# Attention inside a four-layer kernel: how the row maxima are made, where their banks lie, and what sets the order

## The chip, the cores and the metric

The kernel runs on one core of a Trainium2 chip. The metric is device time in microseconds (us) of one execution, as the median of several runs. The engines are named as the profile names them: PE (TensorE, matrix products), PEld (its weight loads), DVE (VectorE), ACT (ScalarE), POOL (GpSimd), SP (SyncE, which issues DMAs). Matrix products write to PSUM, eight banks of 512 fp32 columns on 128 partitions.

## What is computed

The reference chains four layers over x of shape (2, 2048, 256): a state-space layer, a product-key layer, causal attention, and a mixture of eight experts. The two that the change touches, cut to what matters (8 product-key heads with 32 + 32 keys, `DTK` 4; 16 attention heads of 16; `eh` is the gate of the chosen experts):

```python
q0 = _l2norm(q[..., :HALF])
q1 = _l2norm(q[..., HALF:])
...
s0 = jnp.einsum('bshq,kq->bshk', q0, k0)
s1 = jnp.einsum('bshq,kq->bshk', q1, k1)
ts0, ti0 = jax.lax.top_k(s0, DTK)
ts1, ti1 = jax.lax.top_k(s1, DTK)
comb_s = (ts0[..., :, None] + ts1[..., None, :]).reshape(B, S, H, DTK * DTK)
...
w = jax.nn.softmax(top_s, axis=-1)
...
out = jnp.einsum('bshko,bshk->bso', up, eh * w)
...
Q, K = _rope_pair(Q, K)
...
scores = jnp.einsum('bhqd,bhkd->bhqk', Q, K)
causal = jnp.triu(jnp.ones((n, n), dtype=bool), k=1)
scores = jnp.where(causal, -jnp.inf, scores)
attn = jax.nn.softmax(scores / jnp.sqrt(jnp.float32(HEAD_DIM)), axis=-1)
ctx = jnp.einsum('bhqk,bhkd->bhqd', attn, V)
ctx = ctx.transpose(0, 2, 1, 3).reshape(bsz, n, d)
return ctx @ Wo + bo
```

## The kernel before

The layers are stages that run one after another on all engines. The change touches three of them.

**Product keys** (`product_keys`) handle 16 pairs of token tiles. Per pair DVE scales the 1024 scores of two tiles by the inverse norms (`scale`), marks the four best of each 32 (`Search`), masks and sums the exponentials (which ACT makes), and writes `a0` and `last_w`. POOL then makes, per tile, the product table `prod` of 8 heads x 256 experts (L884) and adds one column (L890). PE sums the 8 heads while it turns the tile (L792: 8 products into one bank), DVE multiplies by the gates, PE applies the up-projection (L801). PE also makes the queries and the gates' inputs for later tiles (L751).

**Route** computes places for the experts and has SP load the first attention group (L1309, L1310) once the split rows are stored.

**Attention** has 8 groups (2 batches x 4 groups of 4 heads). Queries and keys are fp32 values split into three bf16 parts; six products of parts (6 x 16 = 96 rows, `MROW`) give the scores. Row 96 of the queries holds minus the row's maximum and row 96 of the keys holds ones, so that the score product (L1634, 97 rows) subtracts the maximum. An item is a block of 512 queries of a group (four items per group, `qt` 0 to 3, with 4, 8, 12 and 16 key tiles); a round is two groups, and four rounds are run.

For the maxima, PE computes the scores transposed (L1608, queries on partitions, up to 512 keys, 96 rows of the array), adds a mask on the diagonal (L1611), and DVE reduces them (L1761). A unit is one PSUM bank: one head at 512 or 384 keys, two heads at 256, four at 128; two banks rotate. When an item is done, DVE negates its maxima (L1773), PE turns them into a row (L1619), ACT copies it to `mrow` (L1719), and POOL's `place` issues four DMAs into row 96 of the queries (L1573). A step is one key tile of an item: two pairs of score products (L1634, with the mask at L1637 on the diagonal), two exponentials on ACT (L1711), and the value product (L1648), which uses the array as four strips of 32 columns, one for each head. At the end of an item ACT copies the sums (L1739), PE turns them (L1659), and DVE divides (L1781, L1784). Rows and turned sums share one bank (`pR`).

The order is written by `attention_timeline`: maxima are spread over the steps by their widths, two items ahead, with a fixed `STEP_COST`. The maxima of three items (`AHEAD`) come before the first scores. Then one body of the order runs in a hardware loop three times and once more as the last round. SP loads the operands of a group in one go as soon as the group before in its slot is done (L1309).

## Time and profile before

| | us |
|---|---|
| median of 3 runs | 2242.19 |
| lowest and highest | 2239.13, 2246.89 |
| the profiled execution | 2248.1 |
| its span, first to last instruction | 2246.3 |

The profile is one execution. Its times are counted from the span's start. A row of the timeline gives start and duration of an instruction, or of several of a kind with their count, then the idle time of the engine just before and what ended it. "issue" is idle time that ended with nothing that the profile shows. Durations of matrix products overlap, so the cost of one is read from its start to the start of the next. PE's granted clock is given as a share of 2.4 GHz.

### The profile page before, as it was taken

Reading aid. Unit: us, or ns where it says so; the run is one execution under the profiler, and the core shown is the slowest. Engines: PE = TensorE matmul, PEld = TensorE weight load, DVE = VectorE, ACT = ScalarE, POOL = GpSimd, SP = SyncE. Lnnn points to the kernel's source line nnn. Section 1 sums busy time; section 2 is a strip of 40 time slices with the busy share of each in tenths; the row PEclk is TensorE's granted clock in tenths of the full one; section 3 lists DMA queues with packets and bytes.
Section 4 is the critical chain, followed back from the end, with each engine's and each line's share of the span. In section 5 each row is a group of like instructions: output and inputs, shape, how many; then the busy total and the mean of one; then the engine's idle time right before and its main releaser. Section 6 shows DMA issues by size and latency. Waiting matters only on the chain. (4 is left out here: it accounts for less than half of the span.)

```text
span 2246.3 us, 34134 instructions
## 1 busy us (share of the span) xinstructions
PE 1986.5 (88%) x10814; PEld 1055.6 (47%) x10814; DVE 1438.7 (64%) x4001; ACT 925.6 (41%) x1172; POOL 429.7 (19%) x404
## 2 busy tenths in 40 slices
PE   4989997999976753899997999799999999899997
PEld 3445554677764431233332333233333334677776
DVE  7467884788885964778775777578777870211111
ACT  3013432433312340166664656456666666212221
POOL 4000000344443556000000101000000005222221
PEclk8899999999988985599998999799999999999999
DMA  4200000000003459001304050401304002523220
GB/s 141 95 0 0 0 0 0 1 1 1 1 1 133 128 151 204 1 1 20 49 8 61 1 67 2 68 1 19 50 8 60 1 1 101 182 87 114 105 87 14
DMA packets 65506, 110.44 MB, mean 49 GB/s; under 512 B 13848, under 2 KB 48926, under 8 KB 62544
## 3 DMA queue, kind: packets, MB, share of 16 engines
q1 hardware_dynamic: 55888, 97.20, 18.1%
q0 software_dynamic: 9472, 11.41, 1.9%
q8 instruction: 77, 1.26, 0.2%
q14 instruction: 69, 0.57, 0.1%
HBM read 71.71 MB, written 40.18 MB: 50 GB/s over the span
## 5 line engine op out<-in xcount | busy, mean ns | idle before, releaser
L1761 DVE TENSOR_REDUCE at_peak<-at_pM 128x1 f32<-128x512 f32 (+3 forms) x1120 | 712.2, 673 | 247.8 <-PE at_pM L1608 138.4
L1711 ACT ACTIVATE at_prob<-at_pS 128x1024 f32<-128x1024 f32 (+3 forms) x640 | 550.2, 897 | 347.6 <-PE at_pS L1634 188.9
L1608 PE MATMUL at_pM<-op_k,op_q 96*128 96x512 bf16 (+3 forms) x1280 | 433.1, 369 | 65.6 <-ACT at_masksb L1700 35.5
L1634 PE MATMUL at_pS<-op_q,op_k 97*128 97x512 bf16 (+3 forms) x1280 | 360.8, 352 | 19.4 <-issue 17.7
L1608 PEld LDWEIGHTS at_pM<-op_k,op_q 96*128 96x128 bf16 x1280 | 118.5, 99 | 452.3 <-DVE at_peak L1761 370.5
L1648 PE MATMUL at_pO<-at_prob,op_v 128*17 128x512 f32 (+3 forms) x2560 | 303.7, 541 | 4.6 <-issue 4.6
L1573 POOL DMA_DIRECT2D op_q<-at_mrow x128 | 61.3, 485 | 900.0 <-ACT at_mrow L1719 894.3
L884 POOL TENSOR_TENSOR pk_prod<-pk_a,pk_ex 128x2048 f32<-128x2048 f32 x32 | 116.3, 3635 | 491.5 <-DVE pk_a L979 463.5
L1634 PEld LDWEIGHTS at_pS<-op_q,op_k 97*128 97x128 bf16 x1280 | 116.3, 99 | 123.5 <-ACT at_prob L1711 37.4
L1977 PE MATMUL me_pH<-me_xT,ex_w 128*128 128x320 f32 x512 | 141.3, 437 | 0.6 <-DVE me_xT L2026 0.6
L1987 PE MATMUL me_pO<-ex_w,me_h 128*128 128x256 f32 x640 | 139.6, 379 | 0.6 <-ACT me_h L2008 0.6
L1987 PEld LDWEIGHTS me_pO<-ex_w,me_h 128*128 128x128 f32 x640 | 120.9, 190 | 17.2 <-ACT me_h L2008 1.1
L792 PE MATMUL pk_pT<-ident,pk_prod 128*128 128x128 f32 x1024 | 118.9, 277 | 1.2 <-POOL pk_prod L890 1.1
L792 PEld LDWEIGHTS pk_pT<-ident,pk_prod 128*128 128x128 f32 x1024 | 117.0, 194 | 2.9 <-issue 2.6
L1977 PEld LDWEIGHTS me_pH<-me_xT,ex_w 128*128 128x128 f32 x512 | 98.4, 192 | 41.4 <-issue 2.4
L1611 PE MATMUL at_pM<-at_masksb,identb 128*128 128x128 bf16 x512 | 104.2, 230 | 0.0
L1637 PE MATMUL at_pS<-at_masksb,identb 128*128 128x128 bf16 x512 | 104.2, 223 | 0.0
L2008 ACT ACTIVATE me_h<-me_pH,me_b1e 128x320 f32<-128x320 f32 x128 | 67.5, 527 | 78.9 <-PE me_pH L1977 78.9
L2039 DVE TENSOR_TENSOR me_eo<-me_pO,ex_b 128x256 f32<-128x256 f32 x40 | 17.0, 425 | 122.2 <-PE me_pO L1987 122.2
L2026 DVE COPY me_xT<-me_pX 128x256 f32<-128x256 f32 x40 | 15.5, 419 | 122.7 <-PE me_pX L1965 122.7
L1648 PEld LDWEIGHTS at_pO<-at_prob,op_v 128*17 128x17 f32 x2560 | 43.1, 95 | 96.9 <-issue 65.9
L948 DVE MATCH_REPLACE8 pk_rep<-pk_top,pk_s 128x32 f32<-128x32 f32 x512 | 82.6, 176 | 0.1
(233 smaller groups left out, 2466.6 us busy)
## 6 DMA issues: line engine op xcount, KB each, us to landing
ex_w<-in_w SPq DMA_DIRECT2D x16, 1024.0 KB, 8.4
split_rows<-pj_parts SPq DMA_DIRECT2D x32, 384.0 KB, 3.3
op_q<-split_rows SPq DMA_DIRECT2D x48, 256.0 KB, 9.3
op_k<-split_rows SPq DMA_DIRECT2D x48, 256.0 KB, 18.9
moe_in<-ss_empty SPq DMA_DIRECT2D x20, 258.0 KB, 3.8
ex_xe<-moe_in SPq DMA_DIRECT2D x8, 645.0 KB, 4.4
v_padded<-pj_vp SPq DMA_DIRECT2D x32, 136.0 KB, 3.0
op_v<-v_padded SPq DMA_DIRECT2D x8, 544.0 KB, 23.7
```

Source lines behind the costliest of these rows:

```text
L792: last = nc.tensor.matmul(turned[:, e, t * P:(t + 1) * P], prod[:, t, x, e * P:(e + 1) * P], ident[:], start=x == 0, stop=x == PK_HEADS - 1)
L884: nc.gpsimd.tensor_tensor(prod[:, t].rearrange("p h (a b) -> p h a b", a=ROWS_IN), first.broadcast_to(shape), second.broadcast_to(shape), ...
L948: last = nc.vector.match_replace(self.rep3[:, a, :], top[:, a, :], self.s3[:, a, :], -1000.0)
L1608: last = nc.tensor.matmul(bank, q[0:MROW, s, h, i * P:(i + 1) * P], k[0:MROW, s, h, ch * BLK:ch * BLK + width], start=True, stop=ch < qt)
L1611: last = nc.tensor.matmul(bank[:, width - P:width], identb[:], mask_k, start=False, stop=True)
L1634: last = nc.tensor.matmul(pS[:, pair, x, r * P:], k[0:ROWS, s, h, kt * P:(kt + 1) * P], q[0:ROWS, s, h, qt * BLK + r * P:(qt + 1) * BLK], ...
L1637: last = nc.tensor.matmul(pS[:, pair, x, r * P:(r + 1) * P], identb[:], mask_q, start=False, stop=True)
L1648: last = nc.tensor.matmul(pO[32 * h:32 * h + VCOLS, r * P:], v[:, s, kt, h * VCOLS:(h + 1) * VCOLS], prob[:, step % RING, h, r * P:], star ...
L1711: nc.scalar.activation(prob[:, step % RING, pair * 2:pair * 2 + 2, r * P:], pS[:, pair, :, r * P:], ACT.Exp, scale=HD ** -0.5).then_inc(p_ ...
L1761: nc.vector.tensor_reduce(peak[:, heads[0]:heads[0] + n, qs, ch], pM[:, bank_of(it, u), 0:n * width].rearrange("p (h k) -> p h k", h=n), A ...
L1977: last = nc.tensor.matmul(pH[:, n % 4, 0:HC], w1[s][:, d, f * P:(f + 1) * P], xT[s][:, d, k * HC:(k + 1) * HC], start=d == 0, stop=d == DC ...
L1987: last = nc.tensor.matmul(pO[:, t % 2, 0:D], h[:, f, t * P:(t + 1) * P], w2[s][:, f, :], start=f == 0, stop=f == FC - 1)
```

## The change

It has these parts.

1. The maxima are made from the four leading products of parts (64 rows, `MHALF`) in place of six. Heads are paired: the even head has its parts on partitions 0 to 95 and its shift row at 96, the odd head has its leading four on partitions 64 to 127, the last two on 32 to 63 and the shift row at 0 (`TERM_AT`, `SHIFT_AT`). The maxima of a pair are two products on the upper and the lower half of the array's rows, into two banks. The scores still use all six, with 97 rows for even and 128 for odd heads. The mask of the maxima is made of products of 64 columns on either half. At 128 keys a unit has two heads to a bank in place of four.
2. Three banks rotate among maxima, rows and turned sums.
3. The order comes from `Body.arrange`, which keeps a running time for PE, DVE and ACT and picks at each point the event that can start first. There are a first body, a middle one that loops twice, and a last one whose second group goes from `qt` 3 down to 0. The first body starts scores once one item's maxima are done; 36 units of the next round are made in the body before it.
4. SP issues the row DMAs (`place`), with two `mrow` buffers, and the loads of the next group two at a time behind the value products. POOL adds the bias right behind its scatter. Masks, output weights and bias are loaded at the start of `route`.
5. In the product keys ACT copies the raw scores, POOL scales them into `ex` in place of DVE, and POOL adds the upper four heads of `prod` to the lower four, so that PE sums four.

```diff
+HPAIRS = HPG // 2
+MTERMS = 4
+MHALF = MTERMS * HD
+TERM_AT = ([n * HD for n in range(TERMS)],
+           [MHALF + n * HD for n in range(MTERMS)] + [32 + n * HD for n in range(TERMS - MTERMS)])
+SHIFT_AT = (TERMS * HD, 0)
+ROWS_OF = (TERMS * HD + 1, P)
...
                         for e in range(DC):
-                            for x in range(PK_HEADS):
+                            for x in range(PK_HEADS // 2):
                                 last = nc.tensor.matmul(turned[:, e, t * P:(t + 1) * P], prod[:, t, x, e * P:(e + 1) * P], ident[:],
-                                                        start=x == 0, stop=x == PK_HEADS - 1)
+                                                        start=x == 0, stop=x == PK_HEADS // 2 - 1)
...
+                def scale(k, b, h, slot):
+                    pool.wait_ge(s_ok, k + 2)
+                    pool.wait_ge(inv_ok, b * 2 + 3)
+                    if not isinstance(k, int) or k > 1:
+                        pool.wait_ge(prod_ok, k * 2 - 2)
+                    nc.gpsimd.tensor_tensor(ex[:, slot].rearrange("p t (a k) -> p (t a) k", k=NKEY),
+                                            s_[:, slot].rearrange("p t (a k) -> p (t a) k", k=NKEY),
+                                            inv[:, h, slot * 2 * SETS:(slot + 1) * 2 * SETS].unsqueeze(2).broadcast_to((P, 2 * SETS, NKEY)),
+                                            ALU.mult).then_inc(scaled, 1)
...
-                            pool.wait_ge(multiplied, k * 2 + t + 1)
+                            pool.wait_ge(multiplied, (k * 2 + t) * 2 + 1)
+                            nc.gpsimd.tensor_tensor(prod[:, t, 0:PK_HEADS // 2], prod[:, t, 0:PK_HEADS // 2],
+                                                    prod[:, t, PK_HEADS // 2:], ALU.add).then_inc(multiplied, 1)
+                            pool.wait_ge(multiplied, (k * 2 + t) * 2 + 2)
                             clipped = prod[:, t, 0, PK_EXP - 1:]
                             nc.gpsimd.tensor_tensor(clipped, clipped, last_w[:, slot, t], ALU.add).then_inc(prod_ok, 1)
...
-                def scale(k, b, h, slot):
-                    dve.wait_ge(sc_ok, k + 1)
-                    dve.wait_ge(inv_ok, b * 2 + 3)
-                    if not isinstance(k, int) or k > 1:
-                        dve.wait_ge(ex_ok, k - 1)
-                    nc.vector.tensor_tensor(s_[:, slot].rearrange("p t (a k) -> p (t a) k", k=NKEY),
-                                            pS[:].rearrange("p t (a k) -> p (t a) k", k=NKEY),
-                                            inv[:, h, slot * 2 * SETS:(slot + 1) * 2 * SETS].unsqueeze(2).broadcast_to((P, 2 * SETS, NKEY)),
-                                            ALU.mult).then_inc(s_ok, 1)
...
+                operands.load_constants(sp, inp, wo)
                 for stored, value in places.stores:
                     sp.wait_ge(stored, value)
...
-    STEP_COST = 200
...
-            n = 1 << (BLK // width).bit_length() - 1
-            units += [(qs, ch, width, range(h, h + n)) for h in range(0, HPG, n)]
+            units += [(qs, ch, width, (0, 1))] if 2 * width <= BLK else [(qs, ch, width, (r,)) for r in range(HPAIRS)]
...
+class Body:
...
+    BANKS = 3
+    ITEMS = 2 * QT
+    PER = sum(4 * qt + SUB for qt in range(QT))
...
+            at, _, kind, what = min(options)
...
+                pe = at + len(pairs) * (0.03 + 0.00042 * w + (0.14 if diag else 0.0))
...
+                def place(rnd, b, j):
+                    sp.wait_ge(row_ok, rnd * ITEMS + j + 1)
+                    sp.nop().then_inc(relay, 1)
+                    s, qt = b.place(j)
+                    for h in range(HPG):
+                        at = SHIFT_AT[h % 2]
+                        sp.dma_start(q[at:at + 1, s, h % 2, h // 2, qt * BLK:(qt + 1) * BLK],
+                                     mrow[32 * h:32 * h + 1, j % 2, :]).then_inc(row_in[j % 2], 16)
...
+                            moves = operands.moves(rnd * 2 + s + 1, 1 - s)[2 * n:2 * n + 2]
+                            if moves:
+                                sp.wait_ge(pv, rnd * STEPS + e[1] + 1 + RING)
+                                for dst, src in moves:
+                                    sp.dma_start(dst, src).then_inc(g_in[1 - s], 16)
...
-                        bank = pM[:, bank_of(it, u), x * width:(x + 1) * width]
-                        last = nc.tensor.matmul(bank, q[0:MROW, s, h, i * P:(i + 1) * P],
-                                                k[0:MROW, s, h, ch * BLK:ch * BLK + width], start=True, stop=ch < qt)
...
+                        to = [pM[:, bank, x * width:(x + 1) * width] for bank, _ in places]
+                        ends = x + 1 == len(pairs)
+                        for odd in range(2):
+                            at = slice(MHALF * odd, MHALF * odd + MHALF)
+                            last = nc.tensor.matmul(to[odd], q[at, s, odd, r, i * P:(i + 1) * P],
+                                                    k[at, s, odd, r, ch * BLK:ch * BLK + width],
+                                                    start=True, stop=ch < qt, tile_position=(MHALF * odd, 0))
+                            if ends and ch < qt:
+                                last.then_inc(m_made, 1)
                         if ch == qt:
-                            last = nc.tensor.matmul(bank[:, width - P:width], identb[:], mask_k, start=False, stop=True)
...
+                            for x in range(2):
+                                for odd in range(2):
+                                    at = slice(MHALF * odd, MHALF * odd + MHALF)
+                                    cols = slice(width - P + x * MHALF, width - P + (x + 1) * MHALF)
+                                    last = nc.tensor.matmul(to[odd][:, cols], mask_k[at, x, :], identb[at, at],
+                                                            start=False, stop=x == 1, tile_position=(MHALF * odd, 0))
+                                    if ends and x:
+                                        last.then_inc(m_made, 1)
...
-                with pe.Fori(0, ROUNDS - 1) as rnd:
-                    one_round(rnd, False)
-                one_round(ROUNDS - 1, True)
+
+                rounds(pe, one_round)
```

Three places of the order follow. First PE, some full steps of attention: L1608 (after: L1737) is a maxima product, L1634 (L1771) scores, L1648 (L1785) values, L1659 a turn-out, L1611 (L1747) a mask. Before, in the last round:

```order
L1634 MATMUL at_pS<-op_q,op_k 128x512 x2
L1608 MATMUL at_pM<-op_k,op_q 128x512
L1634 MATMUL at_pS<-op_q,op_k 128x512 x2
L1608 MATMUL at_pM<-op_k,op_q 128x512
L1659 MATMUL at_pR<-ident,at_o 128x128 x4
L1648 MATMUL at_pO<-at_prob,op_v 17x512 x4
```

After, in the first body:

```order
L1785 MATMUL at_pO<-at_prob,op_v 17x512 x4
L1737 MATMUL at_pM<-op_k,op_q 128x512 x2
L1771 MATMUL at_pS<-op_q,op_k 128x512 x4
L1737 MATMUL at_pM<-op_k,op_q 128x512 x2
L1785 MATMUL at_pO<-at_prob,op_v 17x512 x4
```

The single heads between the score pairs have become pairs of heads on the halves, at other places among scores and values.

Second PE, at attention's start, behind the first item's row. L1757 (before: L1619) turns the maxima into a row. Before, the third item's row and what follows it:

```order
L1619 MATMUL at_pR<-identb,at_neg 128x128 x4
L1634 MATMUL at_pS<-op_q,op_k 128x512
L1637 MATMUL at_pS<-at_masksb,identb 128x128
L1634 MATMUL at_pS<-op_q,op_k 128x512
L1637 MATMUL at_pS<-at_masksb,identb 128x128
```

After, the first item's row and what follows it up to the first scores:

```order
L1757 MATMUL at_pM<-identb,at_neg 128x128 x4
L1737 MATMUL at_pM<-op_k,op_q 128x512 x2
L1737 MATMUL at_pM<-op_k,op_q 128x128 x2
L1747 MATMUL at_pM<-identb,at_masksb 128x64 x4
L1737 MATMUL at_pM<-op_k,op_q 128x128 x2
L1747 MATMUL at_pM<-identb,at_masksb 128x64 x4
L1737 MATMUL at_pM<-op_k,op_q 128x512 x4
L1737 MATMUL at_pM<-op_k,op_q 128x256 x2
L1747 MATMUL at_pM<-identb,at_masksb 128x64 x4
L1737 MATMUL at_pM<-op_k,op_q 128x256 x2
L1747 MATMUL at_pM<-identb,at_masksb 128x64 x4
L1771 MATMUL at_pS<-op_q,op_k 128x512
```

The first scores have moved from behind the third item's row to five units behind the first one's.

Third POOL, one pair of the product keys, with names of the product-key stage. Before:

```order
L884 TENSOR_TENSOR pk_prod<-pk_a,pk_ex 128x2048
L890 TENSOR_TENSOR pk_prod<-pk_prod,pk_last_w 128x1
L880 REGISTER_ALU
L884 TENSOR_TENSOR pk_prod<-pk_a,pk_ex 128x2048
L890 TENSOR_TENSOR pk_prod<-pk_prod,pk_last_w 128x1
```

After:

```order
L896 TENSOR_TENSOR pk_ex<-pk_s,pk_inv 128x1024
L907 ISA
L911 TENSOR_TENSOR pk_prod<-pk_a,pk_ex 128x2048
L915 ISA
L916 TENSOR_TENSOR pk_prod<-pk_prod 128x1024
L918 REGISTER_ALU
L920 TENSOR_TENSOR pk_prod<-pk_prod,pk_last_w 128x1
L907 REGISTER_ALU
L911 TENSOR_TENSOR pk_prod<-pk_a,pk_ex 128x2048
```

The scaling of the next pair stands ahead of the products of this one, and each table has an addition behind it.

## Rows read from the trace of the kernel before

**Rows 1.** Stretches: from:to, length, busy us of PE, PEld, DVE, ACT, POOL, clock.
```profile
368.00:686.00 318.00, 285.14 (x1696) 216.42 (x1696) 243.94 (x1760) 103.05 (x106) 122.19 (x65) 0.96 0.00 1
875.00:937.00 62.00, 51.67 (x152) 13.51 (x152) 52.07 (x84) 1.36 (x3) 18.06 (x23) 0.50 0.36 93
875.00:1893.00 1018.00, 954.59 (x6400) 341.24 (x6400) 738.56 (x1216) 579.48 (x705) 97.38 (x175) 0.95 0.20 29
1210.00:1429.00 219.00, 211.90 (x1481) 77.97 (x1481) 172.18 (x284) 135.01 (x163) 13.38 (x28) 1.00 0.15 19
```

**Rows 2.** Timeline of PE in a full step: start, us, instruction.
```profile
1206.55 0.60 PE L1634 MATMUL at_pS<-op_q,op_k 97*128 97x512 bf16 x2
1206.98 0.38 PE L1608 MATMUL at_pM<-op_k,op_q 96*128 96x512 bf16 x1
...
1207.64 0.38 PE L1608 MATMUL at_pM<-op_k,op_q 96*128 96x512 bf16 x1
1207.95 1.05 PE L1648 MATMUL at_pO<-at_prob,op_v 128*17 128x512 f32 x8
1208.93 0.60 PE L1608 MATMUL at_pM<-op_k,op_q 96*128 96x512 bf16 x2
```

**Rows 3.** Timeline of PE around a value product 256 wide.
```profile
1172.86 0.63 PE L1648 MATMUL at_pO<-at_prob,op_v 128*17 128x256 f32 x8
1173.42 0.39 PE L1608 MATMUL at_pM<-op_k,op_q 96*128 96x512 bf16 x1
1173.64 0.22 PE L1611 MATMUL at_pM<-at_masksb,identb 128*128 128x128 bf16 x1
1173.70 0.38 PE L1634 MATMUL at_pS<-op_q,op_k 97*128 97x512 bf16 x1
```

**Rows 4.** Timeline of PE and DVE behind the two jumps of the loop.
```profile
1187.19 0.50 PE L1634 MATMUL at_pS<-op_q,op_k 97*128 97x384 bf16 x1 [8.78 <-issue]
...
1192.73 1.89 DVE L1761 TENSOR_REDUCE at_peak<-at_pM 128x1 f32<-128x512 f32 x3 [13.46 <-issue]
...
1438.60 0.50 PE L1634 MATMUL at_pS<-op_q,op_k 97*128 97x384 bf16 x1 [8.91 <-issue]
```

**Rows 5.** Timeline of SP, PE and POOL at attention's start.
```profile
868.42 3.04 SPq L1309 DMA_DIRECT2D op_q<-split_rows  x6
...
875.37 0.26 PE L1608 MATMUL at_pM<-op_k,op_q 96*128 96x128 bf16 x1 [35.46 <-ACT at_masksb L1700]
...
892.42 0.97 POOL L1577 DMA_INDIRECT moe_in<-rows,scatter_at  x1 [0.30 <-issue]
...
937.67 0.63 PE L1634 MATMUL at_pS<-op_q,op_k 97*128 97x512 bf16 x1
```

**Rows 6.** Timeline of ACT near attention's end.
```profile
1871.88 3.89 ACT L1711 ACTIVATE at_prob<-at_pS 128x1024 f32<-128x1024 f32 x4 [0.26 <-PE at_pS L1634]
```

**Rows 7.** Timeline of PE in the product keys.
```profile
537.62 3.60 PE L751 MATMUL pk_pQ<-normT,w_down 128*128 x8
...
544.03 7.31 PE L792 MATMUL pk_pT<-ident,pk_prod 128*128 128x128 f32 x64
```

**Rows 8.** Groups: count, busy us, mean ns, idle before and its causes.
```profile
L1761 DVE TENSOR_REDUCE at_peak<-at_pM 128x1 f32<-128x512 f32 (+3 forms) x1120 | 712.2, 673 | 247.8 <-PE at_pM L1608 138.4
```

**Rows 9.** Timeline of POOL in the product keys.
```profile
444.33 3.64 POOL L884 TENSOR_TENSOR pk_prod<-pk_a,pk_ex 128x2048 f32<-128x2048 f32 x1 [11.01 <-DVE pk_a L979]
...
550.42 3.64 POOL L884 TENSOR_TENSOR pk_prod<-pk_a,pk_ex 128x2048 f32<-128x2048 f32 x1 [10.35 <-DVE pk_a L979]
...
669.04 3.63 POOL L884 TENSOR_TENSOR pk_prod<-pk_a,pk_ex 128x2048 f32<-128x2048 f32 x1 [7.04 <-DVE pk_a L979]
672.81 0.19 POOL L890 TENSOR_TENSOR pk_prod<-pk_prod,pk_last_w 128x1 f32<-128x1 f32 x1
```

**Rows 10.** Groups of POOL with two fp32 operands, and with one bf16.
```profile
L1120 POOL TENSOR_TENSOR pj_rest<-pj_r,pj_parts 128x1024 f32<-128x1024 f32 x16 | 34.4, 2152 | 55.4 <-ACT pj_parts L1148 55.4
L1588 POOL TENSOR_TENSOR res<-res,at_bo 128x256 f32<-128x256 f32 x32 | 22.0, 734 | 0.1
```

565 lines of the change are left out of this document (309 added, 256 removed).

## The prediction

> **What bounds the kernel now.** I read the stretches first, then the groups of instructions, then single steps on each engine, and last the idle time and what ended it. The attention stage runs from 875 to 1893 us of the span, 1018 us of 2246.3 [rows 1]; that is where nearly all of the change lies. In it TensorE (PE) is busy 954.6 us, VectorE (DVE) 738.6, ScalarE (ACT) 579.5. In an undisturbed piece (1210 to 1429) PE is busy 212 of 219 us and DVE 172, at the full clock, so PE sets the pace there. The second stretch that the change touches is the product-key stage, 368 to 686 us, with PE busy 285 of 318 us [rows 1].
>
> What a step costs PE has to be read from starts, since busy times overlap. A maxima product (L1608, 512 wide) is followed after 0.22 us (1173.42 to 1173.64 in [rows 3]), a pair of score products (L1634 x2) after 0.43 (1206.55 to 1206.98 in [rows 2]). Ahead of the value product (L1648) the same maxima product takes 0.31 (1207.64 to 1207.95): 0.09 us more. The value product is followed after 0.98 us (1207.95 to 1208.93). A value product uses four column strips of the array and the others use the whole. A value product 256 wide takes 0.56 us (1172.86 to 1173.42), so in a straight line the others are 0.77 and 0.35, and at width zero 0.14 remains; a mask product takes 0.06 (1173.64 to 1173.70) [rows 3]. I take 0.1 us for each change of the array's tiling, with 0.14 as the upper bound and 0 as the lower.
>
> A group has 40 steps, 28 of them full. Scores: 136 blocks of 512 columns x 0.215 + 64 masks x 0.06 = 33.1 us. Maxima: the same 33.1. Values: 28 x 1.07 + 4 x (0.77 + 0.56 + 0.35) + 12 x 0.09 = 37.8. The four row products and four turn-outs, at some 0.25 and 0.53, 3.1. Together 107 us, 214 for a round of two groups. Measured, a round is 251.4 us between the two jumps back to the loop's start (1187.19 and 1438.60), and each jump has PE idle for 8.8 to 8.9 us and DVE for 13.5 [rows 4]; with the half clock and the small waits behind it I put a jump at 17 us. That leaves 234 for the round, 20 of them waits of PE, above all for the two maxima banks.
>
> **The ends of the stage.** PE starts at 875.37, released by the masks, and the first score product is at 937.67 [rows 5]. In these 62 us only maxima of three items run, DVE is busy 52 us and the clock is at 0.5 [rows 1]. At the far end no maxima are left, and ACT takes 4 exponentials in 3.89 + 0.26 us, that is 2.08 us a step [rows 6].
>
> **The change: PE in attention.** The maxima products now take 64 rows of the array for one head and 64 for the other. If both halves run at once, a group's 136 blocks are 68: minus 29.3 us a round. The trace has no row halves. The nearest rows are the four column strips: eight records, two to a head, take 0.98 us [rows 2], where eight full-array fp32 records of 512 columns (L751) take 3.60 [rows 7]; so strips overlap almost fully. The bounds are 0 and 29.3; I take 29.3 by this row. Against it stand the changes of tiling. Counted in the order, a round has 160 now (two for each value product), and 329, 314, 314 and 274 after: 154 more in a middle round, 15.4 us at 0.1. The mask of a pair of heads becomes four products of 64 columns on alternate halves in place of two of 128; I take them as equal (+-0.05 us a pair, 3 us a round). PE has 214 - 29.3 + 15.4 = 200 us a round.
> That a change of tiling has a price shows in the 0.09 us of [rows 2]. The Trainium skill, TensorEngine Tiling (Array Packing), section Key Properties, says that changing the tiling mode drains the engine: a rule against this change, since each visit to the maxima now is two such changes. By that rule, the trace agrees, the sum below is 2085 us; with no price for row halves it would be rival A's 2040.
>
> **DVE in attention.** The 1120 reductions take 712.2 us [rows 8]; a block of 4 heads x 128 becomes two instructions, 32 more at some 0.13 us, +4 us. DVE has 742 us, 186 a round: close behind PE. The third bank (the row bank joins the maxima banks) lets PE fill ahead; I leave half of the 20 us of waits. A middle round is 210 us.
>
> **Start, jump and end.** Masks, output weights and bias are now queued ahead of the group's operands. Before, the sync engine saw group 0 landed at 868.42 [rows 5] and PE started 7 us later; I take 869, 6 us earlier. The first body starts scores after one item's maxima; it holds 180 of 144 units' maxima, so DVE sets its length: 742/4 x 180/144 = 232, with the first fill, row and landing 240 us. The context's first output writes where the scattered rows lie, and the last scatter is issued at 892.42 [rows 5], before landing; DVE would come there at about 893, so I add 8 us of waiting, and 5 us for PE at the half clock. Queued behind that wait on DVE are the next reductions, and PE waits for their banks. The loop runs twice in place of three times: one jump (15 us on the path) goes. The last body has 36 fewer units: PE 200 - 15 + 10 = 195, 197 with the last turn-out; its descending order leaves some 18 steps at ACT's 2.08. The rows go to SP's queue, where they stand behind operand loads that now come two to a step; SP's wait for a value product holds up both, in the order that PE uses. I charge nothing where a row is made several steps early; where the order has four units between row and score, DVE works meanwhile. POOL adds the bias right behind the scatter, beside attention's start: nothing.
> Sum: 869 + 240 + 8 + 5 + 2 x 210 + 15 + 197 = 1754, against 1893: **minus 139 us**.
>
> **Product keys.** PE's transposing sum is 64 records in 7.31 us a pair of tiles [rows 7]; half goes, 3.65. DVE loses a scaling. POOL gains an addition of 128x1024 per tile and a scaling per pair. Pairs now start 17.68 us apart (444.33 to 550.42, six pairs); the last two, without other PE work, 14.94 (7.04 us idle behind DVE + 7.9 for two products) [rows 9]: this is DVE's pace without its scaling. PE has at most 17.68 - 3.65 = 14.0. POOL's scaling has one operand repeated, as the product of 2048 has (3.64, so 1.82 for half). The addition has two full fp32 operands: 0.734 us for 256 columns, so at most 2.94 for 1024; with one bf16 operand 1024 columns take 2.15 [rows 10]. I take 2.4: the 256-column row less the 0.19 us that one column takes (L890 in [rows 9]), times four. POOL: 2 x (3.64 + 2.4 + 0.19 + 0.28) + 1.82 + 0.2 = 15.0 us, from 14.5 to 16.2. So **POOL becomes the bound**, just above DVE: 15.6 with hand-overs. Twelve pairs x 2.0 = 24 us less; the last pair's products take 13 in place of 7.9, less what PE saves behind them, +3, and the start +3: **minus 18 us** (0 to -30).
> The rows of [rows 10] have POOL dearer where both operands are full fp32. The Trainium skill, GPSIMD Engine Reference, section Performance versus the Vector engine, has the same: two inputs share one read port, and an fp32 addition of 2048 columns takes 4497 ns. By it the addition is an estimated 2.25 us, POOL's pair 14.7, and the sum 4 us lower.
> ACT gets a copy of the raw scores and its exponentials wait for POOL's scaling; behind them stand the query copies that PE's products need. ACT is busy 103 of 318 us [rows 1], and PE has the transposing sum and the up-projection of the pair before it: covered.
>
> The other stages keep their code. In all 157 us: the profiled execution's 2248.1 becomes 2091; the median before is 6 us lower, so **2085 us** by the median.
>
> **Rivals.** (A) *Row halves cost no change of tiling, and DVE is the bound.* For: a half reuses the array's columns as they are; DVE's 186 is near. Against: the 0.09 us. Middle rounds 195, first 238, last 188, starts 5 less: 869 + 238 + 8 + 390 + 15 + 188 = 1708, 46 us better: 2040.
> (B) *The halves run in turn: the change doesn't do what it says.* For: no row of the trace shows row halves. Against: the strips. 0.216 us more for each of 576 units, 124 in all; half-hidden waits go: rounds 240, first 257, last 213: 869 + 257 + 13 + 480 + 15 + 213 = 1847, so 2178.
> (C) *Slower than before: each step from one half to the other drains as a change of tiling does.* A unit has its halves alternate, 208 times a group with the masks, 1664 times. At 0.095 us this is 158 us on top of B: 2336. It decides from (2242 - 2178) / 1664 = 0.04 us a time. Against: the eight records of a value product alternate among strips too and still take 0.98.
> (D) *POOL's addition at its upper 2.94 us* gives 16.1 a pair of tiles and some 10 us less gain: inside the main range.
>
> **How the numbers follow.** Forecast (2055 to 2125) 0.50, A and in between (2020 to 2055) 0.20, B and partial overlap (2125 to 2200) 0.22, C 0.03, better than 2020 by still fewer waits 0.05. The range 2030 to 2180 leaves out less than 2 in 10. A difference of 0.3% (7 us) is what a measurement can tell: faster 0.96, same 0.01, slower 0.03.
>
> **What would show it.** Right: a pair of maxima products (two heads, 512 wide) followed after 0.22 to 0.32 us; score to maxima and back 0.1 dearer; first score near 885; one idle of 9 us with "issue"; middle rounds near 210 with PE and DVE both near full; POOL busy all through the product-key stage at 15 to 16 us a pair. Wrong: 0.43 us for the pair (B), reductions back to back with PE idle (A), rows landing late so that scores wait for the DMA, or the half clock in long stretches because PE waits for DVE.

## The result, and the profile after

| | us |
|---|---|
| before, median of 4 runs beside it | 2243.99 (2239.13 to 2246.89) |
| after, median of 4 runs | 2135.22 (2129.79 to 2136.00) |
| ratio, 95% interval | 0.9512 (0.9488 to 0.9536) |
| the profiled execution after | 2129.79, span 2128.0 |

The change is worth 109 us by the medians, 118 by the two profiled executions (2248.1 and 2129.8: one high in its group, the other low). The forecast was 157.

Where it came from is read at the borders of the stages. The product keys end 8.1 us earlier: the load of the next stage's first weights is issued at 677.35 in place of 685.44. TensorE starts attention at 849.48, before at 875.37 [rows 5]. The last product of attention's outputs is ready at 1775.4, before at 1893.2, so the stage itself takes 926.0 us in place of 1017.9. What follows takes as long as before, 352.6 and 353.1 us. The 8.1 us is the upper end for the product keys: in the eight other runs whose product keys are those of the changed kernel, that load is issued at 679.2 to 682.3, so 3 to 6 us earlier than before.

The stretches of the changed kernel, with columns as in [rows 1]: the stage, then its four bodies (first, the two passes of the middle one, last).

```profile
849.40:1775.50 926.10, 847.53 (x6912) 286.23 (x6912) 732.30 (x1248) 573.37 (x704) 50.66 (x62) 0.93 0.16 34
849.40:1131.00 281.60, 235.84 (x1902) 81.53 (x1902) 225.19 (x384) 145.19 (x178) 50.66 (x62) 0.86 0.18 42
1131.00:1348.20 217.20, 207.71 (x1728) 70.32 (x1728) 182.75 (x313) 143.31 (x176) 0.00 (x0) 0.96 0.18 36
1348.20:1570.10 221.90, 208.50 (x1728) 70.37 (x1728) 182.78 (x313) 143.31 (x176) 0.00 (x0) 0.95 0.19 35
1570.10:1775.50 205.40, 195.47 (x1554) 64.01 (x1554) 141.57 (x242) 141.54 (x174) 0.00 (x0) 0.96 0.11 19
```

VectorE is busy 225 us in the first body and 183 in a middle one, within 3% of the forecast. The column to look at is the clock, the third from the end (behind it stand the share of the DMA engines and the GB/s that they moved): 0.86 in the first body and 0.95 to 0.96 later, where the piece of before in [rows 1] had 1.00.

TensorE's timeline in some full steps, to be held against [rows 2]:

```profile
1204.68 0.39 PE L1737 MATMUL at_pM<-op_k,op_q 64*128 64x512 bf16 x2
1205.00 1.05 PE L1785 MATMUL at_pO<-at_prob,op_v 128*17 128x512 f32 x8
1205.99 0.28 PE L1737 MATMUL at_pM<-op_k,op_q 64*128 64x256 bf16 x2
1206.11 0.22 PE L1747 MATMUL at_pM<-identb,at_masksb 64*128 64x64 bf16 x4
1206.16 0.27 PE L1737 MATMUL at_pM<-op_k,op_q 64*128 64x256 bf16 x2
1206.27 0.22 PE L1747 MATMUL at_pM<-identb,at_masksb 64*128 64x64 bf16 x4
1206.43 1.04 PE L1771 MATMUL at_pS<-op_q,op_k 97*128 97x512 bf16 x4
1207.40 0.39 PE L1737 MATMUL at_pM<-op_k,op_q 64*128 64x512 bf16 x2
...
1215.23 0.39 PE L1737 MATMUL at_pM<-op_k,op_q 64*128 64x512 bf16 x2
1215.45 0.22 PE L1747 MATMUL at_pM<-identb,at_masksb 64*128 64x64 bf16 x4
```

A pair of maxima products is followed after 0.32 us where the tiling changes behind it (1204.68 to 1205.00) and after 0.22 where it doesn't (1215.23 to 1215.45). Four masks of 64 columns take 0.05 (1206.11 to 1206.16), and 0.16 with a change behind them (1206.27 to 1206.43). Four score products take 0.97 up to the next maxima: 4 x 0.22 and 0.1 for the change. So both of the forecast's prices hold.

The waits for the middle pass, engine by engine (us in total, times, longest):

```profile
DVE at_peak L1870 <- PE at_pM L1737: 20.1, 36, 1.4
PE at_pM L1737 <- DVE at_peak L1870: 7.4, 12, 1.4
```

and for the first body:

```profile
PE at_pM L1737 <- DVE at_peak L1870: 42.7, 46, 10.4
DVE at_peak L1870 <- PE at_pM L1737: 30.1, 54, 2.8
DVE at_peak L1870 <- PE at_pM L1747: 15.9, 34, 3.4
DVE at_inv L1892 <- DMA moe_in<-rows,scatter_at: 9.5, 1, 9.5
```

In the first body each of the two engines waits over 40 us for the other. The longest wait of each is the one that the forecast named, the first output behind the scatter:

```profile
888.70 0.26 DVE L1892 RECIPROCAL at_inv<-at_pM 128x16 f32<-128x16 f32 x1 [9.52 <-DMA moe_in<-rows,scatter_at]
890.16 0.61 PE L1737 MATMUL at_pM<-op_k,op_q 64*128 64x512 bf16 x2 [10.38 <-DVE at_peak L1870]
```

The one jump back of the loop, answering to [rows 4], is the idle time on TensorE that ends with "issue":

```profile
1352.47 0.61 PE L1737 MATMUL at_pM<-op_k,op_q 64*128 64x512 bf16 x2 [3.72 <-issue]
1355.27 0.26 PE L1774 MATMUL at_pS<-at_masksb,identb 128*128 128x128 bf16 x1 [1.65 <-issue]
```

In the product keys, pairs start 16.77 us apart over twelve pairs (GpSimd's first products at 439.45 and 640.68); the same twelve of before are 17.48 apart. Timelines of GpSimd and VectorE where they meet within a pair:

```profile
515.38 2.36 POOL L916 TENSOR_TENSOR pk_prod<-pk_prod 128x1024 f32<-128x1024 f32 x1
517.82 1.05 POOL L920 TENSOR_TENSOR pk_prod<-pk_prod,pk_last_w 128x1 f32<-128x1 f32 x1
518.95 1.91 POOL L896 TENSOR_TENSOR pk_ex<-pk_s,pk_inv 128x1024 f32<-128x1024 f32 x1
```

```profile
516.80 2.02 DVE L977 SCALAR_TENSOR_TENSOR pk_ex<-pk_rep,pk_ex 128x1024 f32<-128x1024 f32 x1
```

The addition of one column (L920), 0.19 us in [rows 9], takes 1.05 and ends with VectorE's masking (L977), which itself takes 2.02, where it took 1.22 before: both are longer where they meet.

### The profile page after: what moved, and what is told of

It is laid out like the page before. It is cut to its first block and busy times, and to the rows that moved or that the text cites. A ratio compares the mean times of both kernels' runs of the same rounds, so it can differ in the third digit from the quotient of the medians.

```text
span 2128.0 us, 33672 instructions
## 1 busy us (share of the span) xinstructions
PE 1831.3 (86%) x10814; PEld 950.7 (45%) x10814; DVE 1444.3 (68%) x4017; ACT 931.8 (44%) x1188; POOL 493.0 (23%) x325
## 5 line engine op out<-in xcount | busy, mean ns | idle before, releaser
L1829 ACT ACTIVATE at_prob<-at_pS 128x1024 f32<-128x1024 f32 (+3 forms) x640 | 542.5, 895 | 293.0 <-PE at_pS L1771 162.6
L1771 PE MATMUL at_pS<-op_q,op_k 128*128 128x512 bf16 (+7 forms) x1280 | 342.5, 367 | 2.8 <-ACT at_prob L1829 1.2
L1737 PE MATMUL at_pM<-op_k,op_q 64*128 64x512 bf16 (+3 forms) x1280 | 236.2, 375 | 89.3 <-DVE at_peak L1870 62.9
L1785 PE MATMUL at_pO<-at_prob,op_v 128*17 128x512 f32 (+3 forms) x2560 | 297.0, 536 | 0.0
L1737 PEld LDWEIGHTS at_pM<-op_k,op_q 64*128 64x128 bf16 x1280 | 64.8, 94 | 402.3 <-DVE at_peak L1870 324.4
L1968 POOL COPY ao_cx<-rows 128x1024 f32 x8 | 8.3, 1041 | 883.4 <-POOLq L1962 867.5
L1771 PEld LDWEIGHTS at_pS<-op_q,op_k 97*128 97x128 bf16 (+1 forms) x1280 | 108.3, 99 | 149.1 <-ACT at_prob L1829 56.9
L896 POOL TENSOR_TENSOR pk_ex<-pk_s,pk_inv 128x1024 f32<-128x1024 f32 x16 | 30.7, 1917 | 341.9 <-ACT pk_s L860 340.2
L800 PE MATMUL pk_pT<-ident,pk_prod 128*128 128x128 f32 x512 | 72.3, 304 | 36.4 <-POOL pk_prod L920 36.4
L800 PEld LDWEIGHTS pk_pT<-ident,pk_prod 128*128 128x128 f32 x512 | 68.5, 217 | 39.8 <-POOL pk_prod L920 30.7
L916 POOL TENSOR_TENSOR pk_prod<-pk_prod 128x1024 f32<-128x1024 f32 x32 | 79.5, 2484 | 3.0
```

The source lines that it names most:

```text
L800: last = nc.tensor.matmul(turned[:, e, t * P:(t + 1) * P], prod[:, t, x, e * P:(e + 1) * P], ident[:], start=x == 0, stop=x == PK_HEADS // ...
L916: nc.gpsimd.tensor_tensor(prod[:, t, 0:PK_HEADS // 2], prod[:, t, 0:PK_HEADS // 2], prod[:, t, PK_HEADS // 2:], ALU.add).then_inc(multipli ...
L1737: last = nc.tensor.matmul(to[odd], q[at, s, odd, r, i * P:(i + 1) * P], k[at, s, odd, r, ch * BLK:ch * BLK + width], start=True, stop=ch < ...
L1771: last = nc.tensor.matmul(pS[:, pair, odd, r * P:], k[0:ROWS_OF[odd], s, odd, pair, kt * P:(kt + 1) * P], q[0:ROWS_OF[odd], s, odd, pair, ...
L1785: last = nc.tensor.matmul(pO[32 * h:32 * h + VCOLS, r * P:], v[:, s, kt, h * VCOLS:(h + 1) * VCOLS], prob[:, step % RING, h, r * P:], star ...
L1829: nc.scalar.activation(prob[:, step % RING, pair * 2:pair * 2 + 2, r * P:], pS[:, pair, :, r * P:], ACT.Exp, scale=HD ** -0.5).then_inc(p_ ...
```

## The experiments

Each is an edit of the changed kernel. Bodies and stages are read from the stretches, as above. The runs same_half, full_array, banks2 and busy_all are single executions, so for them no spread of the whole is known. In the changed kernel and four runs that leave the middle body as it is (late_turn and the three on the product keys), its first pass takes 217.2 or 217.3 us; busy_first, which leaves it too, has 216.5.

**Are the halves worth what the sum says?** Two runs take the halves away, one by putting both products on the same half, one by giving both the whole array.

```diff
-                            at = slice(MHALF * odd, MHALF * odd + MHALF)
-                            last = nc.tensor.matmul(to[odd], q[at, s, odd, r, i * P:(i + 1) * P],
...
-                                                    start=True, stop=ch < qt, tile_position=(MHALF * odd, 0))
+                            at = slice(MHALF, P)
+                            last = nc.tensor.matmul(to[odd], q[at, s, 1, r, i * P:(i + 1) * P],
...
+                                                    start=True, stop=ch < qt, tile_position=(MHALF, 0))
```

> The changed kernel, with both products of a pair of heads on the upper half of the array's rows (rows 64 to 127, the odd head's operands for both; so the even heads' maxima are those of the odd heads, and the output differs). Nothing else is moved. Theory 1 (the halves run at once): a pair of products of 512 columns is followed after about 0.54 us in place of 0.32, that is 0.22 for each of 576 units, 29 us a round; some 9 us of waits for the banks and part of the half clock cover a part of it. Middle rounds 217 us -> 235 to 243, the stage 926 -> 985 to 1020, the whole about 2205. Rival (they run in turn already and the gain came from elsewhere): pair still 0.32, stage within 5 us of 926.

```diff
-                            last = nc.tensor.matmul(to[odd], q[at, s, odd, r, i * P:(i + 1) * P],
+                            last = nc.tensor.matmul(to[odd], q[0:TERMS * HD, s, 0, r, i * P:(i + 1) * P],
```

> The changed kernel with maxima products that use the whole array (96 rows, the even head's six terms for both heads of a pair, and one mask product of 128 columns; the output differs), in the same order and on the same three banks. So the maxima are no change of the array's tiling any more, and run in turn. Theory 1 (a change of tiling costs 0.1 us): 15 us a round less than the run with both products on one half, so middle rounds 222 to 228, and a maxima pair between two score pairs takes 0.44. Rival (changes between full array and halves cost nothing): the same rounds as with both on one half, within 3 us.

Measured: 2279.6 us on one half, 2189.6 on the whole array. The middle passes (same_half first, full_array second; a few of TensorE's records are missing where the counts of PE and PEld differ):

```profile
1177.30:1430.30 253.00, 245.29 (x1728) 81.77 (x1728) 183.51 (x313) 143.79 (x176) 0.00 (x0) 0.94 0.14 31
```

```profile
1156.10:1387.90 231.80, 223.80 (x1600) 86.29 (x1600) 183.11 (x314) 143.27 (x176) 0.00 (x0) 0.98 0.16 34
```

And a step of each on TensorE's timeline, same_half, then full_array:

```profile
1234.11 0.60 PE L1737 MATMUL at_pM<-op_k,op_q 64*128 64x512 bf16 x2
1234.64 1.05 PE L1785 MATMUL at_pO<-at_prob,op_v 128*17 128x512 f32 x8
```

```profile
1227.61 0.60 PE L1736 MATMUL at_pM<-op_k,op_q 96*128 96x512 bf16 x2
1228.05 0.60 PE L1766 MATMUL at_pS<-op_q,op_k 97*128 97x512 bf16 x2
```

The pair takes 0.53 us on one half with a change behind it, 0.44 on the whole array with none, 0.32 on two halves with one. That is theory 1 in both runs: the halves run at once, and a change of tiling has a price. Rivals B and C fall. The lengths are another matter: both runs came out longer than expected. With one half the middle pass was to take 235 to 243 us and took 253.0, and the whole was to take about 2205; with the whole array it was to take 222 to 228 and took 231.8. For one half I had expected that waits for the banks would cover a part; TensorE's idle time fell only from 9.5 to 7.7 us.

One half costs 35.8 us a round: 136 x 0.215 = 29.2 for the maxima, some 3 for the masks, which run in turn too, and the rest is put down to the clock (0.94), which no run separates. The whole array is 21.2 a round cheaper than one half: 154 changes at 0.095 are 14.6, and the rest again goes with the clock (0.98). What halves gain over the whole array is 14.6 us a round; the forecast's 29.3 less 15.4 is 13.9. The stage is 52 us shorter for it (978.2 and 926.0), and the whole 54 (2189.6 and 2135.2): about half of the change's 109 us. The whole array with the new order and three banks (231.8 a middle pass) is just 2 us better than the 234 that the forecast put on before without its jump, so in a middle round nearly all of the gain is the halves; the other half of the 109 us lies in the jumps, the first and last bodies, the start and the product keys.

**Is the third bank a matter of 10 us?**

```diff
-    BANKS = 3
+    BANKS = 2
```

> The changed kernel with two banks in place of three for maxima, rows and turned sums (the planner orders anew for two). A unit now fills two banks at once, so with two of them VectorE has nothing while a unit is filled: at least 0.4 us for each of 144 units beside its 186 us a round. Theory: the third bank is no reserve but what lets halves work at all; middle rounds 255 to 290 us in place of 217, slower than before the change. Rival (as the forecast had it, the third bank is worth about 10 us a round): 225 to 230.

Measured: 2495.6 us, and the middle pass 311.8 us, worse than the theory's upper end. With two banks VectorE has nothing while a unit is filled, and the clock drops too (0.80):

```profile
1226.20:1538.00 311.80, 224.24 (x1709) 71.80 (x1728) 184.38 (x312) 143.45 (x176) 0.00 (x0) 0.80 0.13 25
```

The halves tie two banks to each unit, so the third is what pays for the first two. The forecast had the third bank as worth half of 20 us of waits a round. Its 10 us of waits left was right in size (9.5 measured); what the bank is worth was not.

**What made the first body 281.6 us?** Two runs: the first output behind the scatter, and the half clock.

```diff
+                if self.first and j == 0 and pe < 39:
+                    continue
```

> The changed kernel with the first item's turn-out moved later in the order of the first body (nothing behind 39 us of the planner's time may be ahead of it), so that VectorE does not come to the wait for the scatter (9.5 us idle, TensorE 10.4) before the scatter is done. Theory 1 (VectorE is the bound of the first body, so its idle time is on the path): first body 281 -> 270 to 273, the whole 9 us less. Rival (the time comes back as later waits, for the row or for the banks, because the order was planned with the turn-out early): less than 4 us.

Measured: 2122.56 us, ratio to before 0.9448 (0.9413 to 0.9482); first body 272.6 us, 9.0 less, the other bodies as they were (217.3, 221.4, 205.5). VectorE's 9.5 us of idle time were on the path. By the medians the whole is 12.7 us below the changed kernel; what lies beyond the body's 9.0 is not assigned.

```diff
+                        if n_ == 0 and extra:
+                            nc.tensor.matmul(pM[:, places[0][0], :], q[0:TERMS * HD, s, 0, 0, i * P:(i + 1) * P],
+                                             k[0:TERMS * HD, s, 0, 0, qt * BLK:(qt + 1) * BLK], start=True, stop=True)
```

> The changed kernel with one more maxima product (whole array, 512 columns, overwritten by the real one) in the first body only, ahead of each of the 37 units that stand directly behind another unit or a row product: between the wait for the first bank and the wait for the second, where TensorE waits for VectorE anyway. Theory 1 (the half clock is a main part of the 28 us that the first body took more than forecast: its clock was 0.86, and while it lasts each unit's fill leaves VectorE idle for 0.17 us): the first body's clock rises to 0.93 or more and its length falls from 281 to 268 to 274 us, though TensorE does more. Rival (VectorE sets the pace there whatever the clock): first body 281 within 3 us, or longer by up to 5. Middle and last bodies unchanged in both.

Measured: first body 278.9 us, 2.7 less, at clock 0.88. The theory's 7 to 14 us did not come, nor its clock of 0.93: the filler doesn't bring the clock back, as the start of the stage shows (after, then busy_first):

```profile
849.40:867.00 17.60, 8.90 (x85) 4.48 (x86) 13.13 (x24) 0.60 (x1) 13.34 (x15) 0.50 0.30 105
```

```profile
852.00:870.00 18.00, 15.77 (x100) 5.67 (x101) 13.88 (x25) 0.60 (x1) 13.73 (x15) 0.50 0.30 104
```

TensorE is busy 15.8 of 18 us in place of 8.9 of 17.6, and the clock stays at half. So this run can't say what the half clock costs in the first body; that stays open. The whole was 2122.77 us, 12 below the changed kernel, though the edit touches the first body alone; in this trace the second middle pass took 217.0 us in place of 221.9, so the jump back was nearly free. The cause stays open.

**Does the half clock in the middle rounds come from the gaps?**

```diff
-                            maxima(rnd, b, e[1], e[2], e[3])
+                            maxima(rnd, b, e[1], e[2], e[3], at_ > 0 and [x[0] for x in b.events[:at_] if x[0] in "USVRT"][-1:] in (["U"], ["R"], ["T"]))
```

> The changed kernel with the extra maxima product of the run busy_first (whole array, 512 columns, overwritten by the real one) in all bodies, ahead of each unit that follows another unit, a row or a turn-out on TensorE: 41 in the first body, 10 in a middle one, 6 in the last. Theory (in the middle rounds the clock falls to half behind TensorE's waits of 0.7 to 1.4 us for VectorE, and that costs some 8 us a round): with the gaps filled the clock of the middle bodies rises from 0.96 to 0.99 or 1.00 and their length falls from 217 to 210 to 213. Rival (such short filler doesn't hold the clock, as it did not in the first body, or the half clock costs nothing since VectorE is waited for anyway): clock 0.95 to 0.97, middle bodies 216 to 219.

Measured: middle passes 214.8 and 218.6 us, clock 0.98 and 0.97: halfway between theory and rival. Only the first can be read: it is 2.4 us less than the 217.2 that five runs agree on, while the second, with the jump in it, has taken 217.0 to 221.9 without any edit of this body. TensorE's timeline where the first group gives way to the second, in the changed kernel and then with filler (L1733):

```profile
1295.17 0.23 PE L1737 MATMUL at_pM<-op_k,op_q 64*128 64x128 bf16 x2 [0.44 <-DVE at_peak L1870]
...
1295.77 0.66 PE L1795 MATMUL at_pM<-ident,at_o 128*128 128x128 f32 x4 [0.20 <-DVE at_peak L1870]
1296.58 0.40 PE L1757 MATMUL at_pM<-identb,at_neg 128*128 128x128 bf16 x4 [0.16 <-DVE at_peak L1870]
1297.73 0.40 PE L1737 MATMUL at_pM<-op_k,op_q 64*128 64x256 bf16 x2 [0.76 <-DVE rows L1895]
...
1299.32 0.50 PE L1737 MATMUL at_pM<-op_k,op_q 64*128 64x384 bf16 x2 [0.76 <-DVE at_peak L1870]
```

```profile
1298.58 0.39 PE L1733 MATMUL at_pM<-op_k,op_q 96*128 96x512 bf16 x1
1299.31 0.28 PE L1740 MATMUL at_pM<-op_k,op_q 64*128 64x256 bf16 x2 [0.34 <-DVE rows L1898]
...
1300.60 0.34 PE L1740 MATMUL at_pM<-op_k,op_q 64*128 64x384 bf16 x2 [0.46 <-DVE at_peak L1873]
```

In the changed kernel TensorE waits for 0.44, 0.20, 0.16 and 0.76 us here, and then the granted clock is at half (384 columns take 0.50 us in place of 0.34), for some ten us. With filler the last of these waits is 0.34, and the clock holds. Another fall, at the start of the body, remains. So this fall in the middle round does come from TensorE's waits for VectorE. With about half of the lost clock back (0.96 to 0.98), the round is 2.4 us shorter; by that rate a full clock would be worth some 5 us a round, an estimate from one execution.

**What is the product-key part worth, and what stretched the masking?** Three runs: the stage as before, without the addition, and with the scaling back on VectorE.

> The changed kernel with the product-key stage of before (VectorE scales, no addition on GpSimd, TensorE sums eight heads); attention as changed. Both theories: the pairs start 17.7 us apart again in place of 16.6, the stage is 5 to 10 us longer, the whole about 2140, and the masking of the exponentials on VectorE (1024 columns, two inputs) takes 1.22 us in place of a mean of 2.22.

```diff
-                            for x in range(PK_HEADS // 2):
+                            for x in range(PK_HEADS):
...
-                            nc.gpsimd.tensor_tensor(prod[:, t, 0:PK_HEADS // 2], prod[:, t, 0:PK_HEADS // 2],
-                                                    prod[:, t, PK_HEADS // 2:], ALU.add).then_inc(multiplied, 1)
```

> The changed kernel without GpSimd's addition of half the heads; TensorE sums eight heads again; GpSimd still scales. Theory P1 (the forecast's 15.6 us a pair became 16.6 since VectorE's instructions with two inputs and GpSimd's instructions wait for each other): with 5 us less of GpSimd's work a pair, the masking meets it less often and its mean falls from 2.22 to 1.2 to 1.7 us; TensorE's sum is 3.6 us longer; pairs 16.0 to 17.0 apart, the whole within 5 us of the changed kernel. Rival P2 (the masking is slower because what it reads was written by another engine or lies elsewhere, not because of what runs beside it): it stays at 2.2, pairs 17.5 or more, the whole 12 us longer.

```diff
+                    nc.vector.tensor_tensor(s_[:, slot].rearrange("p t (a k) -> p (t a) k", k=NKEY),
+                                            pS[:].rearrange("p t (a k) -> p (t a) k", k=NKEY),
...
-                    nc.gpsimd.tensor_tensor(ex[:, slot].rearrange("p t (a k) -> p (t a) k", k=NKEY),
-                                            s_[:, slot].rearrange("p t (a k) -> p (t a) k", k=NKEY),
```

> The changed kernel with the scaling back on VectorE (from PSUM, as before), but with GpSimd's addition. GpSimd's pair is 13.2 us, VectorE gains 1.2 us of work. P1: the masking still falls beside the products and the addition, so it stays at 1.7 us or more on average wherever the two overlap; pairs 16 to 17 apart, the whole within 6 us of the changed kernel. Rival (the scaling's move is what gained, since VectorE was the bound): 17.2 or more a pair, the whole 10 us longer.

| | pairs apart | masking, mean | next stage's first load | whole (ratio to before) |
|---|---|---|---|---|
| as changed | 16.77 | 2.22 | 677.4 (679.2 to 682.3 in eight other runs with this stage) | 2135.22 (0.9512) |
| pk_old | 17.48 | 1.22 | 684.7 | 2134.35 (0.9501) |
| pk_noadd | 17.92 | 1.22 | 687.8 | 2140.43 (0.9527) |
| pk_noscale | 16.82 | 1.93 | 679.2 | 2132.06 (0.9485) |

The groups of the masking, in the changed kernel, in pk_noadd and in pk_noscale:

```profile
L977 DVE SCALAR_TENSOR_TENSOR pk_ex<-pk_rep,pk_ex 128x1024 f32<-128x1024 f32 x15 | 33.3, 2219 | 4.0 <-ACT pk_ex L864 3.3
```

```profile
L974 DVE SCALAR_TENSOR_TENSOR pk_ex<-pk_rep,pk_ex 128x1024 f32<-128x1024 f32 x14 | 17.1, 1225 | 3.9 <-ACT pk_ex L864 3.3
```

```profile
L964 DVE SCALAR_TENSOR_TENSOR pk_ex<-pk_rep,pk_ex 128x1024 f32<-128x1024 f32 x15 | 28.9, 1926 | 0.7
```

P1 stands, its rival falls: with GpSimd's addition gone, nothing on GpSimd meets the masking, which is back at 1.22 us while all it reads is written as in the changed kernel. But the price I gave pk_noadd was wrong (16.0 to 17.0 us a pair): without the addition a pair takes 17.92, with TensorE's sum longer by what it now adds itself, so the addition is worth 1.15 us a pair.

The move of the scaling is worth nothing that the runs can tell (16.82 without it), and the groups say why. It takes 1.22 us off VectorE. In its place the masking grows from 1.93 to 2.22, and four small instructions of VectorE behind it, which now mostly meet GpSimd's scaling, grow by 0.74 together. The largest of them, before and in the changed kernel:

```profile
L973 DVE TENSOR_TENSOR pk_far<-pk_far,pk_z 128x16 f32<-128x16 f32 x15 | 2.6, 175 | 0.5
```

```profile
L995 DVE TENSOR_TENSOR pk_far<-pk_far,pk_z 128x16 f32<-128x16 f32 x15 | 7.5, 501 | 0.7
```

The stage as changed is 2 to 7 us shorter than in pk_old, and the whole shows nothing of it: 2135.22 and 2134.35 us, with intervals that overlap. Even the better variant, pk_noscale, is at most 3 us below pk_old (2132.06). Against pk_noscale, pk_old starts attention 7.6 us later and needs 3.2 less for it; why isn't settled. So this part of the change is not shown to be worth anything.

**An order from measured prices.** The planner charges no change of tiling. In order2 it charges 0.1 us for each, takes the other prices from the timelines above, prefers a unit that could start now by 0.1 us, and holds back the values of a new item while an older turn-out is due; the first turn-out is late as in late_turn.

```diff
-            if v_next < n_steps and 2 * v_next + 1 < s_next:
+            if v_next < n_steps and 2 * v_next + 1 < s_next and not (self.steps[v_next][2] == 0 and any(j < self.item_of[v_next] - 1 for j in copied)):
...
-            at, _, kind, what = min(options)
+            at, _, kind, what = min(options, key=lambda o: (o[0] + {'R': 0, 'T': 0, 'U': 0, 'S': 0.1, 'V': 0.1}[o[2]] + (0.05 if MODE[o[2]] != mode else 0.0), o[1]))
+            at += 0.1 if MODE[kind] != mode else 0.0
+            mode = MODE[kind]
...
-                pe = at + 0.1 + 0.0019 * width(n)
+                pe = at + 0.04 + 0.00164 * width(n)
```

> The changed kernel with the order planned from the costs that the traces show: 0.1 us for each change of the array's tiling, a pair of maxima 0.22, scores 0.44, values 0.88, and a preference of 0.1 us for a unit of maxima over scores or values; the first turn-out late as in the run late_turn. By these costs the planner has 264, 218 and 198 us for the three bodies of the changed kernel and 259, 212 and 197 for these. Theory 1 (what is left of the middle rounds' waits comes from where the units stand): middle rounds 217 -> 211 to 214, first body 267 to 272, the whole 12 to 18 us below 2135. Rival (the waits and the half clock come back elsewhere): middle rounds 216 or more, and only late_turn's 10 us are left.

In order3, 38 units of the next round in place of 36 are made in the body before it, the preference over values is 0.15 us, and the first turn-out is later still:

```diff
-        self.lead = sizes[0] + sizes[1] + 3 * sizes[2] // 4
+        self.lead = sizes[0] + sizes[1] + 18
```

> As order2, but with 38 in place of 36 units of the next round made ahead, and a preference of 0.15 us over values; the planner has 259.5, 211.2 and 194.5 us for the three bodies (order2: 259.4, 212.0, 196.9). If the planner with measured costs is right to a few us, the whole falls by 2 to 5 us below order2's 2097; if what is left is the half clock and not the order, it is 2097 within 3.

> As order3, with the product keys of the run pk_noscale (VectorE scales, GpSimd adds half the heads, TensorE sums four). There the whole was 3 us below the changed kernel, at the edge of what can be told; so 0 to 4 us below order3, and the best of the runs.

Measured: order2 2096.92 us, ratio 0.9336 (0.9310 to 0.9362), bodies 266.3, 214.1, 214.8 and 198.8. That is 38 us below the changed kernel, where I had expected 12 to 18, and 26 below late_turn. By the bodies it is 15.3 in the first, 3.1 and 7.1 in the middle, 6.5 in the last: 32 in all, the difference of the two profiled executions. The planner had put the three bodies at 5, 6 and 1 us less; what came beyond that, in fewer waits and less half clock, it can't see. order3: 2097.77, no further gain in the whole. Its first middle pass falls to 209.7 us, but the pass with the jump back takes 5.2 more. order3_noscale: 2093.57, ratio 0.9323 (0.9296 to 0.9350), the best of the runs, 7% below the kernel before. Its first middle pass:

```profile
1116.10:1325.80 209.70, 201.63 (x1705) 68.71 (x1728) 182.18 (x313) 142.65 (x176) 0.00 (x0) 0.99 0.16 37
```

With TensorE idle for some 8 us and the clock at 0.99, a middle round is the forecast's 210. The changes of tiling did not get fewer: counted on TensorE's timeline, a first middle pass has 314 in the changed kernel, 312 in order2 and 319 here. What kept the changed kernel from 210 was the placing of its units, by way of waits and the half clock.

## Where the prediction held, and why its gain was too high

The time, 2135, lies in the range of 2030 to 2180 and 50 us above the forecast. It lies outside the band that had the highest chance (2055 to 2125), and in the one that the prediction kept for halves that run in turn or overlap in part (2125 to 2200). That is not what happened: the halves overlap in full, and the time was lost elsewhere. The attention part was to give 139 us and gave 110 in the profiled pair, the product keys 18 and gave 8.

- **PE in attention, 214 to 200 us a round: held.** Row halves run at once (0.22 for a pair, 0.43 on one half), a change of tiling costs 0.09 to 0.10, the masks are even cheaper (0.05 for four of 64 columns; I had two of 128 at 0.12). By the Trainium skill, TensorEngine Tiling (Array Packing), Key Properties, changing the mode drains the engine; the trace agrees, and the pair of runs above prices it. Those four masks alternate between the halves, so going from tile to tile within a mode drains nothing: rival C's premise fails, rival B's with same_half, and rival A's with the 0.10.
- **Middle round, 210: measured 217.2.** PE's idle time is 9.5 us, the forecast's 10. The step that failed is the clock: I took it as full in the middle rounds. At 0.96 over 217 us up to 8.7 us of TensorE's work are lost, and without these and the 9.5 the round is 199, the forecast's 200. By busy_all the clock is worth some 5 of the 7.2 us that the round is too long; in order3_noscale, with 0.99 and much the same idle time and changes of tiling, all 7.2 are gone. Two such rounds came to 14.4 us more.
- **The first body, 240 + 8 + 5 = 253: measured 281.6, the largest miss (+29).** The step that failed is "DVE sets its length", taken as reductions back to back. VectorE's 225 us busy are within 3% of the 232, but it stood idle 56 us: 9.5 for the scatter (forecast 8) and 46 for units that were not filled yet, on cold stretches 0.17 us at every unit and more where scores and values came between. TensorE was busy 236 us, at a clock of 0.86, and idle 46, nearly all of it for VectorE. So neither sets the length alone; each waits for the other. It is what the prediction had named as a sign of being wrong: the half clock in long stretches because PE waits for DVE. A better order gave 6 us of it back (272.6 to 266.3); how much the half clock costs there stays open (busy_first).
- **The last body, 197: measured 205.3.** The forecast put 10 us on TensorE's own work there, and its idle time is 9.9. The clock is at 0.96 again: over 205 us up to 8.2 us of its work, the size of the miss.
- **The jump, 15: measured 4.7** as the difference of the two middle passes, and between 0.5 (busy_first) and 6.4 (same_half) in the runs. I took the length of before's two jumps as a property of a jump; it is not one.
- **The start, 6 us earlier: measured 17.8 beside the product keys' 8.1.** The reading of [rows 5] was right: SP's issue at 868.42 ends its wait for the first group's loads.

```profile
SPq L1309 <- DMA op_v<-v_padded: 15.2, 1, 15.2
```

  From there to TensorE's start at 875.37, behind the copy of the masks, are the 7.0 us that the forecast took off. The step that failed is that it left the landing where it was. From the issue of the first of these loads to the landing of the last it took 31.8 us before (836.65 to 868.42) and 23.6 after (825.85 to 849.48), and 2.7 more come from the projections, which the change doesn't touch. The last load alone, before and after, issued here and landed at 868.42 and 849.48:

```profile
842.20 0.43 SPq L1310 DMA_DIRECT2D op_v<-v_padded  x1
```

```profile
837.16 0.42 SPq L1343 DMA_DIRECT2D op_v<-v_padded  x1
```

```profile
849.48 0.29 PE L1737 MATMUL at_pM<-op_k,op_q 64*128 64x128 bf16 x2 [20.39 <-DMA op_v<-v_padded]
```

  Before, the masks, weights and bias (issued from 851.88) and thirteen transfers of the scatter ran beside it, after only three of the scatter; and the queries and keys come in 24 loads of half the size in place of 12. Which of these made it faster no run separates.

  The attention terms close the account: +28.6 + 14.4 - 10.3 + 8.3 = +41 us for the stage, and 12 less at the start.
- **Product keys, 15.6 us a pair: measured 16.8.** The additions on GpSimd (2.4 forecast, 2.36 where VectorE doesn't meet them) and its scaling (1.82, 1.92) were sized well, though the 2.4 does not follow as it is worded: 0.734 less 0.19, times four, is 2.18, and with 0.19 once for the instruction 2.37. The step that failed is VectorE's pace, which I took from before (14.94), where GpSimd was idle some 10 us a pair beside it. Now GpSimd is busy for 228 of the 260 us from 400 to 660. The masking takes 1.0 us more and the four small instructions 0.74, which makes 16.7, and GpSimd's own short addition waits for VectorE in turn. The Trainium skill states this: by SBUF — State Buffer, section Who interferes with whom, a VectorE instruction with two SBUF inputs and a GpSimd instruction that reads SBUF exclude each other, and the loser waits for the whole of the other. The timelines agree: the masking from 516.80 outlasts the addition that ends at 517.74, and the one-column addition from 517.82 ends with the masking at 518.8. It was the rule that spoke against this part of the change, and the forecast did not weigh it.

## What to carry to other kernels

Price an operation on a freed-up engine by what its neighbours then meet: VectorE's durations measured beside an idle GpSimd don't hold beside a busy one. A sum of busy times found the pace of a steady round here to 7 us of 217, but not a stretch in which two engines hand banks to each other one by one: there each gap is idle time, and can be paid again by the half clock behind it. And if a planner writes the order, give it the prices that the trace shows: with these, a preference for units and the held-back values, order2 is 26 us below late_turn, beside 109 of the change itself. Which of the three brought how much was not separated; it was not fewer changes of tiling, since a middle pass has 312 in place of 314.

## What the runs showed of the hardware that I had not expected

- The clock can stay at half with TensorE busy 88% of the time: 15.8 of 18 us at 0.50 in busy_first's start. In a middle round one filler product in each of ten gaps kept it at full in one place where it had fallen (busy_all, from 1297), but not at the start of the body.
- A jump back in a loop cost TensorE 8.8 us of idle time before, 3.7 and 1.7 after, and the difference of two passes was 0.5 us in busy_first in place of 4.7, with an edit of the first body alone.
- VectorE instructions of 16 columns with two inputs took up to 0.50 us on average in place of 0.175 with GpSimd busy beside them, while reductions, with one input, kept their 1.22.
